# The second expert layer in two waves of tokens, two experts to a tile of 128 rows

**Profiler page.** One profiled execution on the slowest core, in us unless ns is written; L12 is line 12 of the kernel. 1 busy time (PEld: TensorE's weight loads), 2 busy tenths in 40 slices (PEclk: granted clock), 3 DMA queues, 4 the chain that ended last, 5 costly groups with the idle time before them and its releaser, 6 DMA issues.

```text
span 246.4 us, 2941 instructions
## 1 busy us (share of the span) xinstructions
PE 149.3 (61%) x910; PEld 122.4 (50%) x910; DVE 160.2 (65%) x419; ACT 88.7 (36%) x150; POOL 77.8 (32%) x85
## 2 busy tenths in 40 slices
PE   3995400189679000899999999969305999900000
PEld 3542400189568000588888878858205999800000
DVE  6748898648998527499978787782502688713332
ACT  2874496425725002385537143344001233200000
POOL 1314777000000068880110106237630000017770
PEclk9999555559999655599999999995555799975555
DMA  6999997699964322320000001003229499524674
GB/s 190 329 427 346 418 428 297 214 394 395 382 230 164 124 65 85 100 82 9 3 1 0 0 3 64 23 1 110 85 79 355 131 299 295 175 94 142 191 215 135
DMA packets 26753, 43.62 MB, mean 177 GB/s; under 512 B 2288, under 2 KB 22896, under 8 KB 25072
## 3 DMA queue, kind: packets, MB, share of 16 engines
q1 hardware_dynamic: 23664, 35.04, 39.9%
q0 software_dynamic: 3072, 8.39, 10.9%
HBM read 24.55 MB, written 18.87 MB: 176 GB/s over the span
## 4 chain that ended last, share of the span: by engine, by line
PE 44%; issue 19%; POOL 11%; DMA 11%; DVE 10%; ACT 2%; POOLq 1%; SPq 1%; DVEq 0%; ACTq 0%
PE O L983 13%; POOL ring L338 6%; PE XT L970 6%; PE O L1043 6%; PE PV L1030 5%; PE PQ L1030 5%; PE PG L1030 5%; POOL rows_by_expert L334 4%; DMA xt<-in_x 3%; DMA ring<-results_by_expert,row 2%; DMA results_by_expert<-xf 2%; PE XT L865 2%; DVE xs_lo L679 2%; PE RT L921 2%; DMA ring<-rows_by_expert 2%
## 5 line engine op out<-in xcount | busy, mean ns | idle before, releaser
L338 POOL DMA_INDIRECT ring<-results_by_expert,row x32 | 32.3, 1010 | 92.0 <-issue 92.0
L983 PE MATMUL O<-w_exp,xs_hi 128*128 128x256 f32 x128 | 37.1, 321 | 5.7 <-DVE xs_lo L679 5.4
L970 PE MATMUL XT<-ident,ring 128*128 128x128 f32 x128 | 22.0, 305 | 28.0 <-DMA ring<-rows_by_expert 17.1
L334 POOL DMA_INDIRECT rows_by_expert<-xf,row x32 | 32.0, 1000 | 18.7 <-issue 9.4
L464 ACT CAST xs_hi<-XT 128x512 fp32r<-128x512 f32 x32 | 18.7, 586 | 48.7 <-PE XT L970 48.6
L679 DVE TENSOR_TENSOR xs_lo<-XT,xs_hi 128x512 fp32r<-128x512 f32 x32 | 22.1, 690 | 19.8 <-ACT xs_hi L464 19.1
L713 DVE SCALAR_TENSOR_TENSOR xt<-ring,half_w,xt 128x256 f32<-128x256 f32 x32 | 15.3, 483 | 29.7 <-DMA ring<-results_by_expert,row 29.7
L983 PE MATMUL O<-w_exp,xs_lo 128*128 128x256 f32 x128 | 33.6, 295 | 0.0
L983 PEld LDWEIGHTS O<-w_exp,xs_hi 128*128 128x128 f32 x128 | 26.2, 204 | 10.3 <-DVE xs_lo L679 10.0
L970 PEld LDWEIGHTS XT<-ident,ring 128*128 128x128 f32 x128 | 17.0, 159 | 28.2 <-DMA ring<-rows_by_expert 17.2
L331 POOL TENSOR_TENSOR rstd<-var_eps,neg_half 128x4 f32<-128x4 f32 x12 | 12.4, 1030 | 49.9 <-DVE var_eps L568 49.9
(11 more groups left out here) (119 smaller groups left out, 267.9 us busy)
## 6 DMA issues: line engine op xcount, KB each, us to landing
w_mask<-in_masks_T SPq DMA_DIRECT2D x8, 1024.0 KB, 23.2
ring<-rows_by_expert SPq DMA_DIRECT2D x16, 512.0 KB, 5.8
results_by_expert<-xf SPq DMA_DIRECT2D x14, 512.0 KB, 3.4
rows_by_expert<-w_mask SPq DMA_DIRECT2D x4, 1024.0 KB, 13.7
xt<-in_x SPq DMA_DIRECT2D x4, 512.0 KB, 6.3
out_x<-xt SPq DMA_DIRECT2D x8, 256.0 KB, 2.7
work<-in_att_w SPq DMA_DIRECT2D x1, 1024.0 KB, 12.7
results_by_expert<-xf SPq DMA_DIRECT2D x4, 256.0 KB, 2.2
```

What stands on the lines that cost most here:

```text
L334: pool.indirect_dma_start(xs_dram, bass.IndirectOffsetOnAxis(ap=row[:, t:t + 1], axis=0), xf[:, t, :], None, bounds_check=LAST_ROW, oob_is ...
L338: pool.indirect_dma_start(yt[:, t, :], None, ys_dram, bass.IndirectOffsetOnAxis(ap=row[:, t:t + 1], axis=0), bounds_check=LAST_ROW, oob_is ...
L970: ins = pe.transpose(XT[b][:, at:at + P], xs[:, 2 * m + s, k * P:(k + 1) * P], ident[:, :])
L983: ins = pe.matmul(O[b][:, s * D:(s + 1) * D], part[:, b, (s * KC + k) * P:(s * KC + k + 1) * P], w_exp[:, 2 * q + s, k, :], start=(k == 0 ...
```

**Old kernel.**

| | before |
|---|---|
| time, median of 3 | 248.54 us |
| profiled execution: time, span | 248.21 us, 246.4 us |
| busy PE, DVE, ACT, POOL | 149.3, 160.2, 88.7, 77.8 us |
| mean granted TensorE clock | 0.777 |
| the second layer's experts, first transpose to last product | 186.80 to 215.57 us of the span |
| gathers of the second layer, first to last issue | 220.28 to 239.87 us |

**Task.**

```python
def ffn(x):                                   # x: 2048 tokens of 256, 32 experts
    probs = softmax(einsum('bsd,ed->bse', x, router_w))
    top1_w, top1_idx = max(probs, -1), argmax(probs, -1)
    w_scaled = clip(round(weight / 0.5), -1, 1) * scale[:, None]
    for e in range(32):                       # each token keeps its own expert's y
        y = einsum('bsi,oi->bso', x, w_scaled * expert_masks[e])
        out = where(top1_idx == e, y * top1_w, out)
    return out

x = x + 0.5 * ffn(layernorm(x))
x = x + attention_memory(layernorm(x))        # gated projections, decaying sum, output projection
x = x + 0.5 * ffn(layernorm(x))
```

**Change tried.** In the second layer the tokens go in two waves, groups 0 and 1 and groups 2 and 3. Each wave has its own 64 slots for each of the 32 experts, so that a tile of 128 rows holds two experts and a wave has 16 tiles. Ranks start anew in each wave, from other base rows. The two experts' halves of a tile are put into the old attention buffers `xa_hi` and `xa_lo`, each with 64 zero columns beside it, and a product adds both experts' multiplications in the same accumulators. GpSimd writes those zeros. The first wave's rows are loaded when its own scatters are through, and its eight tiles are gathered, into the `work` buffer, when its own results are sent. Exponentials and weights of the second layer's routing are computed once for all groups in place of group by group. The order in which TensorE makes the groups' logits is kept, the loops being written out.

```diff
-            for i in range(GROUPS + 3):
+            for i in range(GROUPS + 1):                       # GpSimd
                 if i + 2 < GROUPS:
                     inv_std("A", i + 2, QA + i + 2)
                 if i == 3:
                     scatter(1, 0)
                 if 0 <= i - 1 < GROUPS:
                     inv_std("F", GROUPS + i - 1, GROUPS + i - 1)
-                if i > 3:
-                    scatter(1, i - 3)
+                if i == 3:
+                    scatter(1, 1)
+                    pool.wait_ge(pq_ready, KC * GROUPS)
+                    for part in (xa_hi, xa_lo):
+                        pool.tensor_scalar(zeros_between(part), ones_f[:, :].unsqueeze(1).to_broadcast([P, 4 * KC, P]), 0.0,
+                                           None, ALU.mult).then_inc(zeroed, 1)
+            scatter(1, 2)
+            scatter(1, 3)
+            pool.wait_ge(ld_done, KC * GROUPS)
+            all_sent(0)
+            take(1, 0, WAVE_TILES)
             all_sent(1)
             rounds(1)
-            take(0, TILES)
+            take(1, WAVE_TILES, TILES)
...
             sp.wait_ge(x1_done, TILES)                        # SyncE
-            sp.wait_ge(scattered, 2 * 16 * TILES)
+            scattered_wave(sp, 0)
             for c in range(SLOTS):
                 load_rows(1, c)
...
                 for c in range(CHUNKS):
-                    if c + SLOTS < CHUNKS:
+                    if L == 0 and c + SLOTS < CHUNKS:
                         load_rows(L, c + SLOTS)
                     send_results(L, c)
+                    if L == 1 and c == 1:
+                        scattered_wave(sp, 1)
+                        load_rows(L, WAVE_CHUNKS)
+                        load_rows(L, WAVE_CHUNKS + 1)
+                    if L == 1 and 1 < c < WAVE_CHUNKS:
+                        load_rows(L, WAVE_CHUNKS + c)
...
+                    act.wait_ge(zeroed, 2)                    # ScalarE, L == 1
+                    act.copy(own_halves(xa_hi, b), XT[b][:, :].rearrange("p (m h c) -> p m h c", h=2, c=PW)).then_inc(xt_out, 1)
...
+                    dve.tensor_tensor(own_halves(xa_lo, b), XT[b][:, :].rearrange("p (m h c) -> p m h c", h=2, c=PW),
+                                      own_halves(xa_hi, b), ALU.subtract).then_inc(xt_lo, 1)
...
+            add_mem_and_norm(3)                               # VectorE, after the attention loop
+            number(1, 1)
+            choose(1, 2)
+            norm_bias("F", GROUPS + 3, GROUPS + 3)
+            number(1, 2)
+            choose(1, 3)
+            number(1, 3)
+            top_weights(1)
             too_many(1)
             set_flag(1)
             experts(1)
...
+                    pe.wait_ge(zeroed, 2)                     # TensorE, L == 1
+                    for s in range(2):
+                        for h in range(2):
+                            for k in range(KC):
+                                at = ((s * KC + k) * 2 + h) * P
+                                for n, part in enumerate((halves(xa_hi), halves(xa_lo))):
+                                    ins = pe.matmul(O[b][:, s * D:(s + 1) * D], part[:, b, at:at + P],
+                                                    w_exp[:, (2 * (2 * q + s) + h) % E, k, :],
+                                                    start=(h == 0 and k == 0 and n == 0),
+                                                    stop=(h == 1 and k == KC - 1 and n == 1))
```

More of the change, by code:

```diff
@@ L44, in macaron_block @@
     SLOTS = TILES // CHUNK
+    WAVES = 2
+    PW = P // WAVES
+    WAVE_GROUPS = GROUPS // WAVES
+    WAVE_TILES = TILES // WAVES
+    WAVE_UNITS = PAIRS // WAVES
+    WAVE_CHUNKS = CHUNKS // WAVES
     RING = TILES // 2
@@ L57, in macaron_block @@
     ys_tiles = ys_dram.rearrange("(e p) d -> p e d", p=P)
+    xs_half = xs_dram.rearrange("(v p) d -> p v d", p=PW)
+    ys_half = ys_dram.rearrange("(v p) d -> p v d", p=PW)
     out_rows = out.rearrange("b s d -> (b s) d").rearrange("(t p) d -> p t d", p=P)
@@ L83, in macaron_block @@
         xf = sb("xf", [P, TILES, D])
-        xs, ys, yt = ring, xf, ring
+        xs, ys = ring, xf
         xT = ring[:, :, :].rearrange("p t d -> p (t d)").rearrange("p (g k t) -> p g k t", g=GROUPS, k=KC)
@@ L99, in macaron_block, with halves, zeros_between, own_halves @@
         lgT = work[0:E, :, 0, :]
+        def halves(tile):
+            return tile[:, :, :, :].rearrange("p b k t -> p b (k t)")
+        def zeros_between(tile):
+            return tile[:, :, :, :].rearrange("p b k t -> p (b k t)").rearrange("p (m c) -> p m c", c=2 * P)[:, :, PW:PW + P]
+        def own_halves(tile, b):
+            both = tile[:, b].rearrange("p k t -> p (k t)").rearrange("p (m h c) -> p m h c", h=2 * WAVES, c=PW)
+            return both[:, :, 0::2 * WAVES - 1, :]
+        yt = [ring, work[:, :, :, :].rearrange("p a k t -> p (a k t)").rearrange("p (t d) -> p t d", d=D)]
         w_raw = work[:, 0:2].rearrange("p a k t -> p (a k t)").rearrange("p (w k d) -> p w k d", w=4, k=KC)
@@ L104, in macaron_block @@
         xs_lo = sb("xs_lo", [P, 2, 2 * KC * P], F32R)
[L105 to L108, removed]
+        one = load[:, :, :, :].rearrange("p b k t -> p (b k t)")
+        xs_one = one[:, 0:KC * P].rearrange("p (k c) -> p k c", k=KC)
+        w_one = one[:, KC * P:KC * (P + D)].rearrange("p (k o) -> p k o", k=KC)
+        mask_one = one[:, KC * (P + D):KC * (P + 2 * D)].rearrange("p (k o) -> p k o", k=KC)
+        x_one, y_one = (one[:, KC * (P + 2 * D) + i * D:KC * (P + 2 * D) + (i + 1) * D] for i in range(2))
         w_nat = sb("w_nat", [P, KC, D])
@@ L121, in macaron_block @@
         iota_e = sb("iota_e", [P, E], I32)
-        expert = sb("expert", [P, E], BF16)
+        expert = sb("expert", [P, 1 + WAVES, E], BF16)
         prefer = sb("prefer", [P, E])
@@ L183, in macaron_block @@
         slot_done, limit_done, late_done, row_done = sems("slot_done", "limit_done", "late_done", "row_done")
-        scattered, cn_ready, most_done, over_done = sems("scattered", "cn_ready", "most_done", "over_done")
+        scattered, scattered_b, zeroed, cn_ready, most_done, over_done = sems("scattered", "scattered_b", "zeroed", "cn_ready", "most_done", "over_done")
         lowmax_done, low_ready, low_f_done, flag_done = sems("lowmax_done", "low_ready", "low_f_done", "flag_done")
@@ L204, in macaron_block @@
         XT_ATT, XT_FFN = [XT_EXP[0] + PAIRS], [[], []]
[L205 to L211, removed]
+        for g in range(1, GROUPS):
+            XT_ATT.append(len(uses))
+            uses = uses + A
+        for g in range(GROUPS):
+            XT_FFN[1].append(len(uses))
+            uses = uses + F
         XT_EXP[1] = len(uses)
@@ L228, in sent, with y_slot, scattered_wave @@
             return 16 * ((CHUNKS // SLOTS + (i == SLOTS - 1)) * L + n)
+        def y_slot(L, c):
+            return c % SLOTS if L == 0 else WAVES * (c // WAVE_CHUNKS) + c % WAVES
+        def scattered_wave(eng, wave):
+            if wave == 0:
+                eng.wait_ge(scattered, 16 * (TILES + WAVE_TILES))
+            else:
+                eng.wait_ge(scattered_b, 16 * WAVE_TILES)
         def rounds_needed(eng, L):
@@ L253, in send_results @@
             def send_results(L, c):
-                i = c % SLOTS
+                i = y_slot(L, c)
                 parts = 2 if c == CHUNKS - 1 else 1
@@ L276, in rounds @@
                             sp.wait_ge(v["tile_free"], n + 1)
-                            sp.dma_start(x_one.unsqueeze(1), xs_tiles[:, bass.ds(e, 1), :]).then_inc(v["rows"], 16)
+                            if L == 0:
+                                sp.dma_start(x_one.unsqueeze(1), xs_tiles[:, bass.ds(e, 1), :]).then_inc(v["rows"], 16)
+                            else:
+                                for w in range(WAVES):
+                                    sp.dma_start(x_one[w * PW:(w + 1) * PW].unsqueeze(1), xs_half[:, bass.ds(e + w * E, 1), :]
+                                                 ).then_inc(v["rows"], 16)
                             sp.dma_start(mask_one.unsqueeze(1), masks_T[:, bass.ds(e, 1)]).then_inc(v["mask"], 16)
                             sp.wait_ge(v["yout"], n + 1)
-                            sp.dma_start(ys_tiles[:, bass.ds(e, 1), :], y_one.unsqueeze(1)).then_inc(v["back"], 16)
+                            if L == 0:
+                                sp.dma_start(ys_tiles[:, bass.ds(e, 1), :], y_one.unsqueeze(1)).then_inc(v["back"], 16)
+                            else:
+                                for w in range(WAVES):
+                                    sp.dma_start(ys_half[:, bass.ds(e + w * E, 1), :], y_one[w * PW:(w + 1) * PW].unsqueeze(1)
+                                                 ).then_inc(v["back"], 16)
                     sp.wait_ge(v["tile_free"], ROUNDS * E + 1)
@@ L335, in scatter_tile, with take_tile @@
                                         None, bounds_check=LAST_ROW, oob_is_err=False).then_inc(done, 16)
-            def take_tile(t, done):
```

(194 more changed lines are left out.)

16 lines of the change are left out of this document (8 added, 8 removed).

**Forecast.** After the attention the kernel is a relay of routing, scatters, experts and gathers, with TensorE setting the experts' pace. Terms -2.4 - 10.4 + 17 = about +4 us, less 2 us given back: 250.5 us predicted, range 246.5 to 255.

**Outcome.** Slower: a run takes 0.97% more time than it did.

The changed kernel takes 251.31 us (median of 4 runs, 250.56 to 252.15) beside 248.56 us for the kernel before on the same chip: a ratio of 1.0097, 95% interval 1.0072 to 1.0123, slower by 2.75 us. The profiled execution has a span of 248.8 us, 2.4 us more than the 246.4 us of before.

A forecast was written before the change was run, and what follows sets the result against it.

The forecast's parts named there:

- the doubled matmuls set the pace, for 17 us less 2: Experts on TensorE: 16 matmuls a unit in place of 8, about 15 us over 16 units, plus about 2 at low clock.
- the two reasons given for the 2 us less: In the experts: matmuls packed without stalls (0.11 us instead of 0.12) and an earlier clock ramp should give back 2 us.
- eight gathers go under the second wave, for 10.4 us: After the experts: eight of sixteen gathers, 1.30 us each, go under the second wave, 10.4 us off the time.
- the last group's normalisation would slip behind scatters and zeros: On GpSimd: last 1/std behind four scatters (5.2 us) and two zeroings (4 us); last normalisation from 166.12 to about 174.7.
- only 2.4 us of the wait for rows would be won: Before the experts: counts' end slips from 175.82 to about 184.4, so only some 2.4 of TensorE's 10.97 us wait are won.
- The sum: Whole kernel: -2.4 - 10.4 + 17 = about +4 us, of which 2 us should be given back.
- the other side that the forecast named: Cheap zeroing ends routing 3 us earlier, longer product hides ScalarE's and VectorE's part; end near 246 us; faster given 0.25.

**Why the prediction was right, and which of its terms were off.**

The forecast was 250.5 us in a range of 246.5 to 255, slower; the kernel took 251.31 us beside 248.56 before. The main cause of that outcome is GpSimd's program order. The change pays 13.5 us for a second set of multiplications and gets 10.5 us back by gathering the first wave early. It was to get another 11 us back by starting the experts before the last rows are scattered, and it did not, since the last group's 1/std, one operation of 1.0 us that its layernorm needs, had been put behind four scatters and two zeroing operations on the same engine. With that one operation back ahead of them and nothing else altered, the kernel took 241.28 us, 3.2% below the kernel before.

Point by point:

- *That the doubled matmuls set the pace, for 17 us less 2.* Right in kind. A unit went from about 1.53 to 2.36 us, and the stretch from first product to last scaling from 26.37 to 39.84 us: +13.47 where the net forecast was 15. Doubling the shorter of the products of before (0.94 us) gave 1.92, as expected. But TensorE did not set the pace alone in the kernel before: each product started 0.05 to 0.08 us after VectorE had its remainder ready, and every other one took 1.20 us. That slack went into the longer product, so the last 14 units cost 10.9 us more and not 14 x 0.94 = 13.2. The first two cost 2.57 us more (first product to second scaling, 7.32 in place of 4.75) where the forecast had 3.9, since the clock rose within the second product (granted clock 0.50 from 193 to 194 us, 1.00 from 195 on). So of the two reasons given for the 2 us less, the ramp of the clock came in part (1.3 us); matmuls packed at 0.11 us did not come: 16 in 1.92 us are 0.12 each. The rest is slack that the forecast did not name. With the second expert's matmuls left out the pace was 1.53 us again, and the kernel took 243.80 us.
- *That eight gathers go under the second wave, for 10.4 us.* Right: 19.59 us of gathers in the tail became 9.11. The gap ahead of them grew by 0.43 us, which the forecast did not have. Put back to the end, they made the kernel 9.0 us slower (260.30 us), and the units of the second wave kept their 2.36 us.
- *That the last group's normalisation would slip behind scatters and zeros, from 166.12 to about 174.7 us.* Right in kind, short in size: it started at 176.28, 1.6 us later than forecast. The zeroing is 1.5 us of that: it was sized at 4 us by eight times an affine select of 128x128 (0.28 us), which is 2.26 us each and 4.5 for both, and it held GpSimd for 5.5 us (169.42 to 174.93; 2.83 and 2.80 for 128x1024). The forecast also left only 0.7 us for the 1/std and what follows, which took 1.35; scatters that began 0.3 us earlier and took 4.9 us in place of 5.2 made up for that. The Trainium skill, "GPSIMD Engine Reference", section 3.1, has about 2.6 cycles an element for a two-input operation; at the page's clock of 1.2 GHz an estimate by that is 2.2 us for 1024 elements. The zeroing has one input, and yet the trace has 2.8 us; the trace decides.
- *That only 2.4 us of the wait for rows would be won.* It was 1.0 us by the first product, for the same reason: TensorE's counts of tokens per expert, the last step of the routing, ended near 185.9 us and not 184.4.
- *The sum.* -1.0 + 13.5 + 0.4 - 10.5 = +2.4 us in the profiled executions, +2.75 in the medians; the forecast was +2. The doubling cost 1.5 us less than the net forecast and the start won 1.4 us less; by luck the two cancelled, so the centre is better than its terms.

Of the other side that the forecast named, with an end near 246 us, one half came: the longer product hides ScalarE's and VectorE's part of a unit. The other half, routing that ends 3 us earlier because zeroing is cheap, did not: zeroing was dearer, and even without it the 1/std would have stood behind four scatters (4.9 us).

**What to carry to other kernels.**

Where a change moves work onto a lightly loaded engine, read that engine's program order as a queue: GpSimd was busy for a third of the span, and still one small operation that the whole relay waited for started 12 us after its input was there, behind work that was not yet needed. Put the operation whose result is awaited first, above all where the work ahead of it hangs on a later event of another engine. And when a wait of 11 us disappears from the chain and the next stage starts only 1 us earlier, look for what else was stretched: here the wait moved ahead of the last group's routing.

**What the runs showed of the hardware.**

- A GpSimd `tensor_scalar` of 128x1024 in float32 takes 2.8 us, 2.7 ns an element of a partition; an affine select of 128x128 took 0.28 us, 2.2 ns an element.
- An operation of VectorE can stand still while GpSimd zeroes; this was seen once, in one execution. In the kernel with the 1/std moved ahead, the fourth `limit` of the second layer runs into the second zeroing, which ends at 175.87:

```profile
174.72 1.18 DVE L669 TENSOR_SCALAR limit<-best 128x4 f32<-128x4 f32 x1
175.35 0.55 DVE L675 TENSOR_TENSOR pos<-hot,PQ 128x128 f32<-128x128 bf16 x1
```

  It takes 1.18 us where its seven others take 0.16, and ends at 175.90 with the zeroing; TensorE's counts then wait 0.76 us for `pos`, where in the changed kernel, without such a stall, they wait 0.47. The Trainium skill, "SBUF — State Buffer", section "Who interferes with whom", has it that VectorE and GpSimd share a pair of ports to the buffer, and that a `tensor_scalar` can be of the kind that waits for a whole GpSimd instruction; by that rule the trace agrees. A `tensor_tensor` with two inputs there, run 0.2 us earlier under the same zeroing, kept its 0.29 us.
- Leaving work out lost some of its own gain: with the second expert's matmuls gone TensorE waited 2.2 us for rows, and over the 5 us after it the granted clock was 0.66 on average (0.50, that is 1.2 GHz, from 206 to 209 us).
